# Feed-forward norm: all logarithms but the last tile's in one go, and the last tile's reciprocal deviation on VectorE

## The edit

The logarithms of parts 0 to 3 are taken in one stretch, then Exp is loaded once and all roots by ScalarE follow, so the second Ln load and the second Exp load of each layer are gone. Part 4 (tile 15) gets its reciprocal deviation from eleven VectorE operations of 128 x 128: half the variance, a bit seed, and three Newton steps of three operations, each waiting for the one before. TensorE's variance(2) and centred(3) move ahead of the last output projection, and variance(3) ahead of centred(4). VectorE saves part 3 inside the last attention step. ScalarE's hn_high(1) moves behind the Gelu load. In the second layer GpSimd's sums of residuals wait for the second scaled group rather than for the first hn_lo.

```diff
@@ GpSimd
                 if l == DEPTH - 1:
-                    pool.wait_ge(s_nlo, GROUPS * l + 1)
+                    pool.wait_ge(s_hn, GROUPS * l + 2)
                     for j in range(GROUPS - 1):
                         residual_sum(j)
@@ TensorE
                     if t == TILES + 1:
                         variance(1)
+                        variance(2)
+                        centred(3)
                     if t >= 2:
                         project_out(t - 2, T - 2, T + 2 if ahead else TILES * (l + 1))
                     if 1 <= t <= TILES:
                         transpose_probs(t - 1, T - 1, 1)
-                    if t == TILES + 1:
-                        variance(2)
-                        centred(3)
...
                 each_tile(-1, TILES + 2, step)
+                variance(3)
                 centred(4)
-                variance(3)
                 variance(4)
-                pe.wait_ge(s_ln, len(FFN_NORM_PARTS) * l + 1)
+                pe.wait_ge(s_ln, 4 * l + 1)
...
                         if j == 0 and c == 1:
-                            pe.wait_ge(s_ln, len(FFN_NORM_PARTS) * (l + 1))
+                            pe.wait_ge(s_ln, 4 * (l + 1))
+                        if j == 0 and c == 2:
+                            pe.wait_ge(s_rt, ROOT_STEPS * l + 1)
@@ ScalarE
                 def inverse_root(j):
-                    part = slice(GROUP * j, GROUP * (j + 1))
-                    act.wait_ge(s_ln, len(FFN_NORM_PARTS) * l + (j + 1 if j < 3 else 5))
+                    part = slice(GROUP * j, P * FFN_NORM_PARTS[j][2])
+                    act.wait_ge(s_ln, 4 * l + j + 1)
                     act_fn(rs[:, part], rs[:, part], ACT.Exp, scale=-0.5).then_inc(s_rs, 1)

-                for j in range(2):
-                    variance_log(j)
+                variance_log(0)
+                variance_log(1)
+                square_centred(3)
+                variance_log(2)
+                variance_log(3)
                 nc.scalar.preload_act_table(ACT.Exp)
                 inverse_root(0)
+                square_centred(4)
                 inverse_root(1)
-                square_centred(3)
                 hn_high(0)
-                square_centred(4)
-                nc.scalar.preload_act_table(ACT.Ln)
-                variance_log(2)
-                variance_log(3)
-                variance_log(4)
-                hn_high(1)
-                nc.scalar.preload_act_table(ACT.Exp)
                 inverse_root(2)
                 inverse_root(3)
                 nc.scalar.preload_act_table(ACT.Gelu)
+                hn_high(1)
@@ VectorE
                     if t == TILES:
                         save_centred(0)
+                    if t == TILES + 1:
+                        save_centred(3)
...
+                def last_tile_root(k):
+                    cols4 = slice(P * (TILES - 1), P * TILES)
+                    half, prod, root = sqf[:, 0:P], sqf[:, P:2 * P], rs[:, cols4]
+                    if k == 0:
+                        dve.wait_ge(s_vp2, len(FFN_NORM_PARTS) * (l + 1))
+                        ins = v.tensor_scalar(half, norm_part(4), EPS, -0.5, ALU.add, ALU.mult)
+                    else:
+                        dve.wait_ge(s_rt, ROOT_STEPS * l + k)
+                        if k == 1:
+                            ins = v.tensor_scalar(root.bitcast(I32), half.bitcast(I32), -0.5, ROOT_SEED, ALU.mult, ALU.add)
+                        elif k % 3 == 2:
+                            ins = v.tensor_tensor(prod, root, root, ALU.mult)
+                        elif k % 3 == 0:
+                            ins = v.tensor_tensor(prod, prod, half, ALU.mult)
+                        else:
+                            ins = v.scalar_tensor_tensor(root, prod, 1.5, root, ALU.add, ALU.mult)
+                    ins.then_inc(s_rt, 1)
+
                 times_rstd(0)
                 scale_shift(0)
-                save_centred(3)
+                save_centred(4)
                 first_low()
-                save_centred(4)
                 times_rstd(1)
                 scale_shift(1)
+                for k in range(ROOT_STEPS):
+                    last_tile_root(k)
+                dve.wait_ge(s_rt, ROOT_STEPS * (l + 1))
                 for j in range(2, GROUPS):
                     times_rstd(j)
                     scale_shift(j)
```

More of the change, by code:

```diff
@@ L32 @@
 NORM_MIN = 1.0e-12
+ROOT_SEED = float(0x5f3759df - (1 << 22) - (1 << 30))
+ROOT_STEPS = 11
 EPS = 1e-5
@@ L43, in build @@
     BF = mybir.dt.bfloat16
+    I32 = mybir.dt.int32
     ALU = mybir.AluOpType
@@ L180, in build @@
         s_nmr, s_fa = sem("final_bias_made"), sem("final_normed_by_scalar")
+        s_rt = sem("last_tile_root_step")
         def after(eng, semaphore, value):
```

## The program it belongs to

```python
for l in range(2):
    h = shift_token(x); q, k, v = split(h @ wqkv[l])
    x = x + local_attention(rotary(l2norm(q) * qs), rotary(l2norm(k) * ksc), v) @ wo[l]
    h = shift_token(x)
    mu, var = h.mean(-1), h.var(-1)
    h = (h - mu) / sqrt(var + 1e-5) * lg + lb        # the norm that the change touches
    a, g = split(h @ w1[l] + b1[l])
    x = x + (a * gelu(g)) @ w2[l] + b2[l]
```

## Baseline

| what | value |
|---|---|
| median of three runs | 506.97 us |
| profiled execution, its own time | 505.46 us |
| its span in the trace | 503.6 us |
| PE busy | 448.7 us (89%) |
| DVE busy | 353.7 us (70%) |
| ACT busy | 356.8 us (71%) |
| POOL busy | 269.4 us (53%) |
| chain that ended last | PE 59%, DVE 16%, ACT 9% |
| mean granted TensorE clock | 0.967 |

### Profiler output for the unedited kernel

How to read it: one execution, slowest core, us unless ns; L and a number is a source line. 1 busy time by engine, 2 the same in 40 slices (tenths; PEclk the granted TensorE clock), 3 DMA queues, 4 the chain that set the end, 5 groups by cost and what they waited for, 6 DMA issues and landing times.

```text
span 503.6 us, 12286 instructions
## 1 busy us (share of the span) xinstructions
PE 448.7 (89%) x4284; PEld 362.9 (72%) x4284; DVE 353.7 (70%) x1129; ACT 356.8 (71%) x1000; POOL 269.4 (53%) x279
## 2 busy tenths in 40 slices
PE   6777889998998699999988899996899999986892
PEld 3455888886776588888875676775788888854671
DVE  2667555567899777778855467998687778755565
ACT  1433443352997788888887977996788888868765
POOL 7321009501336377777743476982577777554851
PEclk9989999998999899999999899998899999999797
DMA  8434400000233423233266001333133222210002
GB/s 260 135 87 78 85 0 2 2 1 0 104 117 115 137 82 92 85 87 86 86 151 102 0 2 43 124 126 115 30 91 93 90 85 86 87 43 0 0 2 83
DMA packets 42184, 37.70 MB, mean 75 GB/s; under 512 B 21986, under 2 KB 28428, under 8 KB 42124
## 3 DMA queue, kind: packets, MB, share of 16 engines
q1 hardware_dynamic: 42124, 36.92, 25.2%
HBM read 27.47 MB, written 9.44 MB: 73 GB/s over the span
## 4 chain that ended last, share of the span: by engine, by line
PE 59%; DVE 16%; ACT 9%; issue 4%; POOL 1%; DVEq 0%; ACTq 0%; POOLq 0%
PE ps L681 7%; PE ps L727 6%; PE ps L715 6%; PE ps L704 5%; PE ps L682 5%; PE ps L736 5%; PE ps L570 3%; PE ps L592 3%; PE ps L792 3%; PE ps L794 3%; PE ps L793 2%; ACT big L934 2%; PE ps L585 2%; DVE ss L1204 2%; PE ps L662 2%
## 5 line engine op out<-in xcount | busy, mean ns | idle before, releaser
L446 POOL TENSOR_TENSOR big<-qk_all,scaled 128x512 f32<-128x512 f32 x64 | 82.4, 1308 | 53.4 <-issue 42.5
L934 ACT ACTIVATE big<-big,smax 128x128 f32<-128x128 f32 x256 | 99.2, 390 | 16.0 <-DVE smax L1249 16.0
L469 POOL TENSOR_TENSOR big<-big,sinv 128x1024 f32<-128x1024 f32 x32 | 60.7, 1897 | 26.7 <-DVE sinv L1255 26.7
L1249 DVE CUSTOM_DVE_ANT_0 big<-ps,mask,qinv 128x128 f32<-128x128 f32 x240 | 67.6, 347 | 5.9 <-PE ps L704 5.9
L681 PE MATMUL ps<-ident,big 128*128 128x128 f32 x256 | 65.8, 295 | 3.8 <-DVE ts L1226 1.4
L934 ACT ACTIVATION_READ_ACCUMULATOR big<-big,smax 128x1 f32 x256 | 48.3, 189 | 0.0
L681 PEld LDWEIGHTS ps<-ident,big 128*128 128x128 f32 x256 | 37.4, 146 | 11.8 <-issue 8.2
L715 PE MATMUL ps<-ident,big 128*128 128x128 f32 x256 | 39.5, 277 | 4.9 <-POOL big L469 3.1
L704 PE MATMUL ps<-kring,qt 64*64 64x128 f32 x1024 | 36.1, 279 | 5.4 <-ACT qt L925 5.4
L940 ACT ACTIVATE big<-ps 128x512 f32<-128x512 f32 x64 | 37.7, 589 | 4.3 <-PE ps L715 4.1
L876 ACT ACTIVATE big<-ps,bias 128x129 f32<-128x129 f32 (+15 forms) x16 | 18.7, 1169 | 30.8 <-DVE bias L1088 30.0
(11 more groups left out here) (168 smaller groups left out, 1212.9 us busy)
## 6 DMA issues: line engine op xcount, KB each, us to landing
v_dram<-v_tmp SPq DMA_DIRECT2D x32, 256.0 KB, 2.0
vs<-v_dram SPq DMA_DIRECT2D x32, 256.0 KB, 2.9
vm<-v_dram SPq DMA_DIRECT2D x62, 128.0 KB, 3.1
scaled<-in_xpos SPq DMA_DIRECT2D x8, 512.0 KB, 6.7
qk_all<-in_rope SPq DMA_DIRECT2D x4, 512.0 KB, 7.6
wqkv<-in_w_qkv SPq DMA_DIRECT2D x2, 768.0 KB, 4.3
big<-in_x SPq DMA_DIRECT2D x4, 256.0 KB, 6.7
out<-qk_all SPq DMA_DIRECT2D x4, 256.0 KB, 2.3
```

Of the source, the lines that this page charges most:

```text
L446: g.tensor_tensor(tc[u][:, heads, :], qk_all[:, t, heads, :], scaled[:, 0, s, t:t + 1, :].to_broadcast([P, HEADS, DH]), ALU.mult).then_inc ...
L469: g.tensor_tensor(pr.rearrange("p (b k) -> p b k", b=8), sc[u].rearrange("p (b k) -> p b k", b=8), sinv[:, :, None].to_broadcast([P, 8, P] ...
L934: act_fn(sc[u][:, P * c:P * (c + 1)], sc[u][:, P * c:P * (c + 1)], ACT.Exp, scale=-1.0, bias=smax[:, u, c:c + 1], accum_out=ssum[:, c:c + ...
L1249: v.tensor_tensor_reduce(sc[u][:, P * c:P * (c + 1)], s, (mask2_first if t == 0 else mask2)[:].rearrange("p a k -> p (a k)"), scale=qinv[: ...
```

## Expected

A serial chain was taken to bound the kernel: ScalarE's loads and roots, VectorE's norm and first gate, TensorE's up projection of group 1. 507.0 + 4 (first layer) + 4.5 (second layer) = 515.5 us, range 510.5 to 519.

## Measured

Run time went up by 1.8%.

| | before | changed |
|---|---|---|
| median | 507.43 us (four runs, 506.41 to 508.13) | 514.95 us (four runs, 514.69 to 517.28) |
| profiled execution, span in the trace | 505.46 us, 503.6 us | 514.89 us, 513.1 us |
| DVE, ACT, POOL busy | 353.7, 356.8, 269.4 us | 363.0, 351.6, 268.6 us |
| mean granted TensorE clock | 0.967 | 0.954 |

The ratio of the runs is 1.0177, with a 95% interval of 1.0142 to 1.0212: 9.0 us of 507.4, with 7.2 to 10.8 us as the bounds (the medians differ by 7.5 us). The kernel is slower, by 1.4 to 2.1%. ScalarE has 5.2 us less to do (four loads of 1.28 us are gone) and VectorE 9.3 us more.

The account below looks back on a forecast made before the run.

Parts of the forecast that it names:

- The late Exp load: First Exp load of the first layer: waits for part 3's logarithm, starts near 274.6 instead of 271.12, 3.5 us later.
- The root steps: VectorE ahead of the first gate: eleven dependent operations of about 0.29 us, about 3.5 us; first layer's gate +3.4 us.
- GpSimd's operations beside the steps: hn_low(1) falls on the first layer's steps, +0.6 us; residual sums on second layer's steps and groups 2 and 3, 2.5 us.
- The rest of the second layer: Second layer without the residual sums: the same chain puts the gate 2 us later than before.
- a shift of the gate reaches the end whole: TensorE follows closely from group 1's up projection, which waits for the first gate, so the gate's shift lengthens the kernel fully.
- possible further loss: First layer: TensorE's longer pause may lower its granted clock; no size given.
- The strongest way to the other side: Exp load undelayed, roots fit VectorE's 3.36 us idle ahead of group 2, gates some 1.3 us earlier: 504.4 us; faster 0.06.

## Afterwards

### Why the prediction was right in its direction and its range, and which term was mis-sized

The prediction was 515.5 us (range 510.5 to 519), as a shift of the first gate by 4 us in the first layer and 4.5 us in the second. The kernel took 514.95 us against 507.43, ratio 1.0177. **The main cause: VectorE's first gate of each feed-forward part, which the up projection of group 1 waits for, came 4.31 and 5.85 us later**, because the Exp load starts 3.5 us later (it waits for the logarithm of part 3) and because eleven root steps (VectorE's operations for the last tile's reciprocal deviation) then stand ahead of groups 2 and 3 and the gates. The steps are the larger part: with nine of the eleven left out and the late load kept, the ratio to the kernel before fell from 1.0177 to 1.0031, with an interval (0.9999 to 1.0063) that includes no change.

- *The late Exp load.* The prediction put it at 274.6 us of the span and VectorE's end of group 1 near 280.7. Measured: 274.81 and 280.63. With all five logarithms in one go and no root on VectorE the load came 1.6 us later still, and the two gates 4.9 us later than before the change. So batching all five costs by itself (ratio 1.0152, 1.0082 to 1.0222): the two loads it saves (2.56 us a layer) are less than the wait it brings to group 0, and before the change those loads fell where VectorE stood waiting for group 2 (3.36 us in the first layer). Group 0's up projection started 2.94 us later, against some 3 us predicted. That start is a second bound close behind the gate: with no root on VectorE, and also without the Newton operations, TensorE ran from group 0's up projection into group 1's without a pause in the first layer, and the start of group 1's was still 3.2 and 2.3 us later than before the change.
- *The root steps.* Predicted 3.5 us (the gate from 283.11 to 286.6 is then +3.5, where the prediction wrote +3.4). Measured 4.55 us in the first layer, of which 1.03 us is one standstill: 3.52 us. Without the nine Newton operations the gates came 3.13 and 2.92 us earlier and the ratio fell to 1.0031. With the roots moved to VectorE and everything else as before the change, the kernel took 1.0% longer (0.7 to 1.3%).
- *GpSimd's operations beside the steps: the mis-sized term.* The prediction took 0.6 us in the first layer and 2.5 us in the second. Measured 1.03 us (one step of 1.32 instead of 0.29 us) and 3.9 us (1.23, 1.26, 1.26 and 1.25 instead of 0.23, 0.29, 0.29 and 0.29 us). A small operation doesn't slow in proportion to its length; it stands until GpSimd's operation is over. With GpSimd's three sums run earlier the second gate came 2.85 us earlier, and the ratio was 1.0116. The Trainium skill says so too ("SBUF — State Buffer", section "Who interferes with whom"): the port pair that VectorE and GpSimd share is an exclusive lock, and the one who issues second blocks until the first is through. The trace agrees, with 1.2 to 1.3 us for the operations of 1.27 us.
- *The rest of the second layer.* Predicted 2 us without GpSimd's part. Measured 5.85 - 3.9 = 1.95 us.
- *That a shift of the gate reaches the end whole.* In sum it nearly did: gates 10.2 us later, and the two stretches from a mark in the norm (the logarithm of part 1) to the second layer's first projection and to the end of the span 11.2 us longer. Stretch by stretch the clock changed it. In the first layer 1.5 us came on top, from a lower granted clock (0.58 of full speed in the first 4 us of group 1's up projection, 1.00 before the change), which the prediction named as a possible further loss. With the same late gate and a clock of 1.00 there, as in the kernel with GpSimd's sums run earlier, the stretch grew by 4.28 us for a gate 4.29 us later. In the second layer the kernel before itself ran the first 4 us of group 1's up projection at 0.50. So did the changed kernel, and its stretch grew by 5.33 us for 5.85 us of the gate. Two kernels with a clock of 1.00 there (GpSimd's sums earlier; no Newton operations) had the gate 3.00 and 2.93 us later and a stretch only 1.1 and 0.9 us longer. And 1.8 us came back in the second layer's attention, where one tile had run at 0.78 before and at 1.00 after.
- *Why the total fits better than its terms.* The gates' shifts were predicted as 8.5 us together and measured as 10.2 us. The clock's 1.5 us of loss and its 1.8 us of gain nearly cancelled, and the second layer's stretch grew 0.5 us less than its gate moved, so the spans differ by 9.5 us. That the clock's share nearly cancelled is luck.
- *The strongest way to the other side* supposed that part 3 would not delay the Exp load and that the steps would fit into the 3.36 us for which VectorE idled. They do come close to fitting when the order of the logarithms is left as it was (first gate 1.05 us later in the first layer). In the changed kernel the same 3.4 us are already taken by the late groups 0 and 1.

What stays open: whether the steps have any place on VectorE that costs nothing. With ten of them behind group 0's gates the kernel was no faster (1.0222, 1.0187 to 1.0256, where the changed kernel beside it had 1.0181, 1.0151 to 1.0211), since group 1's gates and, in the second layer, GpSimd's last residual sums then waited. And no run has the changed kernel's four logarithms in one go with no root on VectorE at all, so the price of the late load alone is known only together with the two steps left when the Newton operations are out: 0 to 3.2 us.

### What to carry to other kernels

Before gathering table loads, look at what the engines behind them are doing: a load that falls into their wait is free, while holding the first group back for later inputs can use up the slack that another part of the change counts on. Moving a short chain to another engine is priced by its place in that engine's program order and by what GpSimd does beside it, not by its busy time. A chain of small dependent VectorE operations is better not run beside GpSimd: here each GpSimd operation of 1.27 us cost it one standstill of 0.8 to 1.1 us.

### What the runs showed of the hardware

- A VectorE operation of 0.23 to 0.29 us took 1.0 to 1.4 us beside one GpSimd operation of 1.27 us. It took 2.53 us (288.59 to 291.12) where two of GpSimd's operations followed each other without a gap, although the second of these started only at 289.68. GpSimd's three sums, 3.82 us beside the small steps, took 4.2 to 4.8 us beside operations of 128 x 512. An operation of 128 x 512 that took 0.69 us alone took 1.67 to 1.80 us. Gates that read PSUM and one SBUF operand kept their 0.75 us beside GpSimd.
- A seed operation that reads and writes int32 costs 0.21 to 0.23 us for 128 x 128, no more than the floating-point one with constants ahead of it (0.28 us, from PSUM).
- ScalarE went on 0.01 to 0.02 us behind the end of a table load of 1.28 us (271.12 + 1.28, next operation at 272.42, in the trace before). The Trainium skill ("ScalarE: Activation LUTs", section "What ACT_TABLE_LOAD costs") gives the load about 1.283 us, which agrees, and a switch with its drain about 2.66 us; here the whole switch took 1.3 us, and the measurement decides.
- The granted clock doesn't follow from the pause ahead of it alone: behind a pause of 1.89 us TensorE ran group 1 of the first layer at 0.58 in the changed kernel, and behind 2.26 us at 1.00 in the kernel that differs only in the second layer. A clock dip that is there in one kernel's trace and not in the other's moved single stretches by 1.6 to 1.8 us, which is why distances from a mark just ahead of the place changed, and not the medians alone, carry the comparison here.
